# Reading a basis chunk as four partition-quarter loads of 32 KB contiguous pieces, with the mixed rows stored by eight transfers

## The chip, the core and the metric

The kernel runs on one core of a Trainium2 chip. The metric is the device time of one launch in microseconds (us); before the change the median of three runs is 3020.88 us (3019.12 to 3029.63).

## The reference, cut to what matters

The program is a chain of four graph layers with a residual and a layer norm after each, on 10000 nodes of width 512 and 5000 edges. The change touches only how the second layer's weights are made. That layer has, for each of two sublayers and each of two relations, a 512 x 512 weight that is a mix of 30 basis matrices:

```python
w = jnp.einsum('rb,bio->rio', att, basis)      # r = 2 relations, b = 30 bases, i = o = 512
x_j = x[col]
for r in range(NUM_RELATIONS):
    gate = jax.nn.sigmoid(x_j @ gate_w[r, :, 0])
    msgs.append(gate[:, None] * x_j @ w[r])
```

Two sublayers of 30 matrices of 1 MB are 60 MB that have to be read once, multiplied by 60 coefficients a sublayer, and reduced to 2 x 2 matrices.

## The kernel before

The kernel has two blocks, one after the other: `prepare` (here about the first 520 us) and `layers_block` (the rest). A barrier stands between them, so whatever makes `prepare` longer makes the launch longer.

`prepare` does three things at once. It sorts the edges by counting (VectorE builds one-hot matrices, TensorE multiplies them). It computes the first layer's product h = x W1 scaled by a column of `dinv`, in 79 node tiles: GpSimd loads a tile of x (L496) and stores a tile of h (L500), TensorE turns it (`turn`, L546) and multiplies it (`dense`, L555 to L557), ScalarE takes the high half (`take_high`, L451) and scales the result (`scale_h`, L458), VectorE takes the low half (L200). And it mixes the bases, in 64 chunks (`CHUNKS` = 32 for each of two sublayers).

A chunk lies in `bases[120, slot, 2048]` (two slots). Its 120 partitions are the 30 bases times four quarters of each matrix (`QUARTERS`, 128 matrix rows each), partition = 4 b + s, and chunk q takes 2048 numbers (8 KB) at the same place q of every quarter. SyncE issues it as one load (L679), after `mix_done` has told that the mix two chunks earlier has read the slot. TensorE's `mix(k)` (L537) waits for the load and for the copy of the mix before, and multiplies with a 120 x 32 coefficient matrix `factors`, whose nonzero places follow the partition order. The result has 8 useful rows (2 relations x 4 quarters) in each of four 32-partition groups j. ScalarE's `keep_mix(k)` copies it from PSUM to `mixed` (L439) and, at every odd k, waits for its own copy and issues the stores of the pair (L445): four transfers, one for each j, of 8 partitions x 2 chunks x 2 KB. `layers_block` reads these rows back as weights.

The order of the work is written out by hand, in each engine's program. Mixes 0 to 4 come before `count("S")`, 5 to 9 after it (L595 to L599), 20 of them in the look-up loop (odd t, L635; even t has a node tile), and from `at = 20` on two mixes come with three node tiles (`mixes_by`). ScalarE's order in the loop is: `scale_h(c-2)`, `take_high(c)`, then the `keep_mix` that fall to tile c (L466 to L471). ScalarE issues its DMAs from the same queue as its arithmetic, so the stores of a pair stand between the copy of the odd mix and the next `scale_h`. TensorE's `dense(c)` waits for `h_scaled` of the tile before (L552), as both use the one bank `ps_h`. On TensorE the order is `turn(c)`, `dense(c-1)`, then the mixes.

Of the kernel before, what the change touches and what calls it, by code (L numbers as in the profile page):

```python
# [9 lines left out]
RELATIONS, BASES = 2, 30  # L10
# [24 lines left out]
def prepare(nc, persist, src, dst, edge_type, edge_weight, mixed_w, att, basis, x, W1, h_rows):  # L35
# [14 lines left out]
    with ctx:  # L50
        def sb(name, shape, dt=F32):
            return ctx.enter_context(nc.sbuf_tensor(name, shape, dt))

        def sem(name):
            return ctx.enter_context(nc.semaphore(name))
# [86 lines left out]
        QUARTERS = 4  # L142
        K = BASES * QUARTERS
        CHUNK = 2048
        CHUNKS = DM // QUARTERS * DM // CHUNK
        bases = sb("bases", [K, 2, CHUNK])
        mixed = sb("mixed", [128, 2, 2, 512])
        factors = sb("factors", [K, 2, 32])
        factors_zeroed, factors_loaded = sem("factors_zeroed"), sem("factors_loaded")
        bases_loaded = [sem(f"bases_loaded{s}") for s in range(2)]  # L150
        mix_done, mix_copied = sem("mix_done"), sem("mix_copied")
        mix_stored = [sem(f"mix_stored{s}") for s in range(2)]
# [13 lines left out]
        def mixes_by(c):  # L166

            if c < ET // 2:
                return MIX_PLACE + c + 1
            return min(2 * CHUNKS, MIX_PLACE + ET // 2 + (2 * (c + 1 - ET // 2) + 2) // 3)  # L170
# [248 lines left out]
        @block.scalar  # L419
        def _(act):  # L420

            act.wait_ge(factors_zeroed, 1)
            with nc.allow_non_contiguous_dma(reason="60 coefficients a layer"):
                for layer in range(2):
                    for q in range(QUARTERS):
                        for rel in range(RELATIONS):
                            at = QUARTERS * rel + q
                            act.dma_start(factors[q:K:QUARTERS, layer, at:at + 1],
                                          att[layer][rel:rel + 1, :].rearrange("a b -> b a")).then_inc(factors_loaded, 16)

            view = [mixed_w[layer].rearrange("m (q c j n) -> m q c j n", c=2, j=4, n=512) for layer in range(2)]

            def keep_mix(k):

                slot, c = k // 2 % 2, k % 2
                if c == 0 and k >= 4:
                    act.wait_ge(mix_stored[slot], 64 * (k // 4))
                act.wait_ge(mix_done, k + 1)
                nc.scalar.activation(mixed[:, slot, c, :], ps_mix[:, :], ACT.Copy).then_inc(mix_copied, 1)  # L439
                if c == 1:  # L440
                    act.wait_ge(mix_copied, k + 1)
                    q = k % CHUNKS // 2
                    for j in range(4):
                        to = view[k // CHUNKS][:, q:q + 1, :, j, :].rearrange("m a c n -> m (a c) n")
                        act.dma_start(to, mixed[32 * j:32 * j + RELATIONS * QUARTERS, slot, :, :]).then_inc(mix_stored[slot], 16)  # L445

            def take_high(c):
                act.wait_ge(x_turned, c + 1)
                if c >= 2:
                    act.wait_ge(h_done, c - 1)  # L450
                nc.scalar.activation(xT_hi[:, c % 2, :], ps_xT[:, :], ACT.Copy).then_inc(x_high, 1)  # L451

            def scale_h(c):

                act.wait_ge(h_done, c + 1)
                if c >= 4:
                    act.wait_ge(h_stored[c % 4], 16 * (c // 4))
                nc.scalar.activation(h_tiles[:, c % 4, :], ps_h[:, 0:DH], ACT.Copy, scale=P.dinv[:, c:c + 1]).then_inc(h_scaled, 1)  # L458

            for k in range(MIX_PLACE):  # L460
                keep_mix(k)
                if k == MIX_PLACE - 2:
                    act.wait_ge(W1_loaded, 16)
                    nc.scalar.activation(W1_hi[:, :, :], h_tiles[:, :, :], ACT.Copy).then_inc(W1_high, 1)
            act.wait_ge(dve_steps, mark["node columns"])
            for c in range(NODE_STEPS):  # L466
                if c >= 2:
                    scale_h(c - 2)
                take_high(c)
                for k in range(mixes_by(c - 1), mixes_by(c)):  # L470
                    keep_mix(k)  # L471
            for c in range(NODE_STEPS - 2, NODE_STEPS):
                scale_h(c)
            for slot in range(2):
                act.wait_ge(mix_stored[slot], 64 * (2 * CHUNKS // 4))

        @block.gpsimd
        def _(pool):
# [51 lines left out]
        def _(pe):  # L530
            def mix(k):

                pe.wait_ge(bases_loaded[k % 2], 16 * (k // 2 + 1))
                if k:
                    pe.wait_ge(mix_copied, k)
                for j in range(4):
                    last = nc.tensor.matmul(ps_mix[32 * j:32 * j + 32, :], factors[:, k // CHUNKS, :],  # L537
                                            bases[:, k % 2, j * 512:(j + 1) * 512], start=True, stop=True)
                last.then_inc(mix_done, 1)
# [25 lines left out]
            def tiles_until(end):  # L565
                while at[0] < end:
                    tile(at[0])
                    for k in range(mixes_by(at[0] - 1), mixes_by(at[0])):
                        mix(k)
                    at[0] += 1  # L570
# [24 lines left out]
            for k in range(MIX_D):  # L595
                mix(k)
            count("S")
            for k in range(MIX_D, MIX_PLACE):
                mix(k)  # L599
# [37 lines left out]
            at = [ET // 2]  # L637
# [28 lines left out]
        @block.sync  # L666
        def _(sp):
            for n, a in enumerate((src, dst, edge_type)):
                sp.dma_start(raw_i[:, n, :], a.rearrange("(t p) -> t p", p=EP)).then_inc(raw_loaded, 16)
            sp.dma_start(raw_f[:, 2, :], edge_weight.rearrange("(t p) -> t p", p=EP)).then_inc(raw_loaded, 16)  # L670
            for a, out in ((dst, key_bc["D"]), (src, key_bc["S"]), (edge_type, low_bc)):
                sp.dma_start(out[:, 0:EDGES], a.partition_broadcast(128)).then_inc(bc_loaded, 16)

            view = [basis[layer].rearrange("b (s i) o -> (b s) (i o)", s=QUARTERS) for layer in range(2)]
            for k in range(2 * CHUNKS):
                if k >= 2:
                    sp.wait_ge(mix_done, k - 1)
                q = k % CHUNKS
                sp.dma_start(bases[:, k % 2, :], view[k // CHUNKS][:, q * CHUNK:(q + 1) * CHUNK]).then_inc(bases_loaded[k % 2], 16)  # L679


class Named:
# [1168 lines left out]
```

## Time and profile before

| | |
|---|---|
| median of three runs | 3020.88 us |
| profiled execution, its own time | 3023.25 us |
| its span, first to last instruction | 3021.4 us |
| TensorE matmul / weight load busy | 75% / 59% |
| VectorE / ScalarE / GpSimd busy | 65% / 42% / 40% |
| mean granted TensorE clock | 0.86 of full |
| bases: loads, size, issue to landing | 64, 960 KB, 9.4 us (median) |
| mixed rows: stores, size | 128, 32 KB |

The busy shares are means over twelve passes and a preparation with different limits, so they say little of the change. All that it touches lies before 500 us; what counts is who waits last in each stretch up to there. The page's slices are 75.5 us each, so these are the first seven.

### The profile page before, as it was taken

What the parts mean: (1) busy time and instruction counts of PE and PEld (TensorE: products, weight loads), DVE (VectorE), ACT (ScalarE), POOL (GpSimd) and SP (SyncE); (2) the same over time, 40 slices, a digit from 0 to 9 for tenths busy, and PEclk for the clock granted to TensorE, in tenths of its full rate; (3) what the DMA queues carried; (4) which work ended last, traced back from release to release, by engine and by line L of the source; (5) the groups of instructions that cost most, each with busy time, mean ns of one, the idle gap of its engine ahead of it and who ended that gap; (6) DMA issues with size and microseconds to landing.
All of it is one profiled execution on the core that took longest, in us unless ns stands there. A gap on an engine that the chain in (4) does not pass through costs nothing. (4 is left out here: it accounts for less than half of the span.)

```text
span 3021.4 us, 48701 instructions
## 1 busy us (share of the span) xinstructions
PE 2257.6 (75%) x11650; PEld 1785.9 (59%) x11650; DVE 1954.7 (65%) x4345; ACT 1258.9 (42%) x2360; POOL 1212.9 (40%) x1496
## 2 busy tenths in 40 slices
PE   5676576502799998979889979999709900399998
PEld 2355455301488886857668868888607700387886
DVE  7457231566577776868756644444598977666887
ACT  0222233523477776645545541111102255434776
POOL 3011222566555553767611122222000077534776
PEclk9797889555699998999989989999859955699999
DMA  7896786676566665877867762222004388655887
GB/s 218 203 246 168 233 240 179 205 230 200 162 204 203 201 200 183 149 142 146 147 219 245 246 213 84 84 89 88 28 0 147 132 259 255 196 167 190 276 269 230
DMA packets 278609, 549.52 MB, mean 182 GB/s; under 512 B 44092, under 2 KB 86720, under 8 KB 270200
## 3 DMA queue, kind: packets, MB, share of 16 engines
q1 hardware_dynamic: 210712, 398.05, 42.8%
q0 software_dynamic: 63152, 144.78, 19.9%
q10 hardware_dynamic: 4656, 5.64, 0.7%
q8 instruction: 38, 0.62, 0.1%
q14 instruction: 51, 0.42, 0.0%
HBM read 395.21 MB, written 193.50 MB: 195 GB/s over the span
## 5 line engine op out<-in xcount | busy, mean ns | idle before, releaser
L1227 PE MATMUL pM<-w_hi,xT_hi 128*128 128x512 f32 (+1 forms) x1766 | 737.8, 418 | 2.6 <-DVE xT_lo L1543 1.8
L1230 PE MATMUL pM<-w_hi,xT_lo 128*128 128x512 f32 (+1 forms) x1766 | 698.4, 395 | 0.0
L1229 PE MATMUL pM<-w_lo,xT_hi 128*128 128x512 f32 (+1 forms) x1766 | 694.5, 393 | 0.0
L1122 POOL DMA_INDIRECT rows<-rows_r,last_D x316 | 344.6, 1090 | 513.8 <-DMA rows_r<-rows 297.4
L1230 PEld LDWEIGHTS pM<-w_hi,xT_lo 128*128 128x128 f32 x1766 | 335.4, 190 | 77.4
L1227 PEld LDWEIGHTS pM<-w_hi,xT_hi 128*128 128x128 f32 x1766 | 336.9, 191 | 60.6 <-DVE xT_lo L1543 4.3
L1229 PEld LDWEIGHTS pM<-w_lo,xT_hi 128*128 128x128 f32 x1766 | 337.9, 191 | 57.5
L1215 PE MATMUL pT<-ident,rows 128*128 128x128 f32 x1112 | 164.9, 278 | 247.2 <-DMA rows<-rows_x,gather_D 199.2
L1190 POOL TENSOR_TENSOR rstd<-ve,half 128x1 f32<-128x1 f32 x316 | 204.9, 649 | 251.1 <-DVE ve L1635 247.0
L1215 PEld LDWEIGHTS pT<-ident,rows 128*128 128x128 f32 x1112 | 137.4, 143 | 280.7 <-issue 248.6
L1215 PE MATMUL pT<-ident,y 128*128 128x128 f32 x656 | 134.1, 325 | 212.0 <-ACT y L1424 207.7
L1469 ACT ACTIVATE rows<-y,nb,rstd 128x512 f32<-128x512 f32 x316 | 254.2, 806 | 85.5 <-DVE nb L1641 85.2
L1376 ACT ACTIVATE xT_hi<-pT 128x512 fp32r<-128x512 f32 (+1 forms) x237 | 125.1, 528 | 294.4 <-PE pT L1215 294.4
L1570 DVE TENSOR_TENSOR_SCAN scan<-same_run_D,scan,pT 128x128 f32<-128x128 f32 (+1 forms) x468 | 190.5, 462 | 83.6 <-PE pT L1215 69.6
L1215 PEld LDWEIGHTS pT<-ident,y 128*128 128x128 f32 x656 | 84.4, 160 | 251.3 <-issue 197.8
L1376 ACT ACTIVATE xT_hi<-scan 128x512 fp32r<-128x512 f32 x164 | 103.6, 631 | 310.0 <-PE pM L1230 282.3
L1624 DVE BATCH_NORM_STATS2 stats<-y 128x6 f32<-128x512 f32 x316 | 218.0, 690 | 0.2
L1122 POOL DMA_INDIRECT rows<-rows_x,gather_D x80 | 87.4, 1092 | 319.1 <-PE pT L1215 303.3
L1227 PE MATMUL pM<-w_hi,rT_hi 128*128 128x512 f32 x476 | 185.8, 390 | 0.0
L1230 PE MATMUL pM<-w_hi,rT_lo 128*128 128x512 f32 x476 | 185.7, 390 | 0.0
L1229 PE MATMUL pM<-w_lo,rT_hi 128*128 128x512 f32 x476 | 185.2, 389 | 0.0
L200 DVE TENSOR_TENSOR xT_lo<-ps_xT,xT_hi 128x512 fp32r<-128x512 f32 x79 | 54.6, 691 | 188.7 <-ACT xT_hi L451 188.3
(292 smaller groups left out, 4593.2 us busy)
## 6 DMA issues: line engine op xcount, KB each, us to landing
rows<-rows_x SPq DMA_DIRECT2D x316, 256.0 KB, 3.2
bases<-in_L_gnn_basis_dram SPq DMA_DIRECT2D x64, 960.0 KB, 9.4
rows_x<-rows SPq DMA_DIRECT2D x237, 256.0 KB
rows_r<-rows SPq DMA_DIRECT2D x80, 256.0 KB
low_bc<-in_x_dram POOLq DMA_DIRECT2D x79, 256.0 KB, 7.7
rows<-in_x_dram SPq DMA_DIRECT2D x79, 256.0 KB, 2.8
rows_a<-rows SPq DMA_DIRECT2D x79, 256.0 KB, 2.7
rows<-rows_a SPq DMA_DIRECT2D x79, 256.0 KB
```

The source lines that it names most:

```text
L200: nc.vector.tensor_tensor(xT_lo[:, c % 2, :], ps_xT[:, :], xT_hi[:, c % 2, :].bitcast(F32), ALU.subtract).then_inc(x_split, 1)
L1122: pool.indirect_dma_start(out=tile[:, ring.slot(p, step), 0:width], out_offset=None, in_=source, in_offset=bass.IndirectOffsetOnAxis(ap=ta ...
L1190: nc.gpsimd.tensor_tensor(rstd[:, s:s + 1], ve[:, s:s + 1], half[:, 0:1], ALU.pow).then_inc(rstd_ready.sem, 1)
L1215: last = nc.tensor.transpose(pT[:, s, k * 128:(k + 1) * 128], tile[:, k * 128:(k + 1) * 128], P.ident[:, :])
L1227: nc.tensor.matmul(dst[:, 0:width], hi[:, at], high_w(k), start=begin and k == 0, stop=False, skip_group_check=not begin)
L1229: nc.tensor.matmul(dst[:, 0:width], hi[:, at], low_w(k), start=False, stop=False, skip_group_check=not begin)
L1230: last = nc.tensor.matmul(dst[:, 0:width], lo[:, at], high_w(k), start=False, stop=k == k_tiles - 1, skip_group_check=not begin)
L1376: nc.scalar.activation(xT_hi[:, s2, 0:width], source, ACT.Relu if p == "N5" else ACT.Copy).then_inc(high.sem, 1)
L1469: nc.scalar.activation(outs[:, stored.slot(p, step), :], y[:, s, :], ACT.Identity, scale=rstd[:, s:s + 1], bias=nb[:, s:s + 1]).then_inc(f ...
L1570: last = nc.vector.tensor_tensor_scan(scan[:, s2, k * 128:(k + 1) * 128], side.same_run[:, bass.ds(step.number(0, 128), 128)], pT[:, s2, k ...
L1624: nc.vector.bn_stats(stats[:, s, :], y[:, s, :]).then_inc(bn_done.sem, 1)
```

## The change

The chunk's partitions are now ordered by quarter, then matrix (partition = 30 s + b), and "quarter" means something else: chunk q of a matrix is 32 KB that lie side by side, and s counts the four 8 KB pieces in it. Each chunk is read by four loads, one for each s, of 30 rows of 8 KB, the rows 1 MB apart. The amount is the same (120 rows of 8 KB), and so are the mixes. The semaphore of a chunk counts to 64. The coefficients go to consecutive partitions instead of every fourth. For the stores, the places in the mixed matrix follow the new order, and as a transfer takes only one relation (4 partitions), a pair of chunks is stored by eight transfers of 16 KB instead of four of 32 KB. The stored matrices are the same.

```diff
-                            act.dma_start(factors[q:K:QUARTERS, layer, at:at + 1],
+                            act.dma_start(factors[q * BASES:(q + 1) * BASES, layer, at:at + 1],
...
-            view = [mixed_w[layer].rearrange("m (q c j n) -> m q c j n", c=2, j=4, n=512) for layer in range(2)]
+            view = [mixed_w[layer].rearrange("(r a) n -> r (a n)", r=RELATIONS)
+                    .rearrange("r (q c s j n) -> r q j s c n", c=2, s=QUARTERS, j=4, n=512) for layer in range(2)]
...
-                    act.wait_ge(mix_stored[slot], 64 * (k // 4))
+                    act.wait_ge(mix_stored[slot], 128 * (k // 4))
...
                     for j in range(4):
-                        to = view[k // CHUNKS][:, q:q + 1, :, j, :].rearrange("m a c n -> m (a c) n")
-                        act.dma_start(to, mixed[32 * j:32 * j + RELATIONS * QUARTERS, slot, :, :]).then_inc(mix_stored[slot], 16)
+                        for rel in range(RELATIONS):
+                            at = 32 * j + QUARTERS * rel
+                            act.dma_start(view[k // CHUNKS][rel, q, j], mixed[at:at + QUARTERS, slot, :, :]).then_inc(mix_stored[slot], 16)
...
-                pe.wait_ge(bases_loaded[k % 2], 16 * (k // 2 + 1))
+                pe.wait_ge(bases_loaded[k % 2], 16 * QUARTERS * (k // 2 + 1))
...
-            view = [basis[layer].rearrange("b (s i) o -> (b s) (i o)", s=QUARTERS) for layer in range(2)]
+            view = [basis[layer].rearrange("b (q s i) o -> q b s (i o)", q=CHUNKS, s=QUARTERS) for layer in range(2)]
...
-                sp.dma_start(bases[:, k % 2, :], view[k // CHUNKS][:, q * CHUNK:(q + 1) * CHUNK]).then_inc(bases_loaded[k % 2], 16)
+                for s in range(QUARTERS):
+                    sp.dma_start(bases[s * BASES:(s + 1) * BASES, k % 2, :], view[k // CHUNKS][q][:, s, :]).then_inc(bases_loaded[k % 2], 16)
```

## Rows read from the trace of the kernel before

**Rows 1.** The page: the span, and DMA engines' busy tenths in 40 slices.
```profile
span 3021.4 us, 48701 instructions
...
DMA  7896786676566665877867762222004388655887
```

**Rows 2.** Waits of TensorE, 45 to 104 us (total us, times, longest).
```profile
PE ps_mix L537 <- DMA bases<-in_L_gnn_basis_dram: 24.3, 7, 5.3
```

**Rows 3.** Timeline, 45 to 104 us (start us, us, what, idle before and releaser).
```profile
57.59 1.93 PE L537 MATMUL ps_mix<-bases,factors 120*32 120x512 f32 x8 [2.90 <-DMA bases<-in_L_gnn_basis_dram]
...
60.21 1.35 ACTq L445 DMA_DIRECT2D rows_mixed<-mixed  x4
62.29 0.20 PEld L537 LDWEIGHTS ps_mix<-bases,factors 120*32 120x32 f32 x8 [4.50 <-DMA bases<-in_L_gnn_basis_dram]
```

**Rows 4.** Windows (length, busy us of PE, PEld, DVE, ACT, POOL; clock, DMA share, GB/s).
```profile
12.00:18.00 6.00, 0.00 (x0) 0.00 (x0) 5.97 (x2) 1.28 (x1) 0.00 (x0) 1.00 0.98 413
58.00:62.00 4.00, 1.52 (x8) 0.00 (x0) 3.45 (x2) 0.60 (x1) 4.00 (x1) 1.00 0.90 213
...
147.00:195.00 48.00, 34.56 (x297) 23.95 (x290) 24.50 (x104) 12.28 (x24) 8.60 (x16) 0.96 0.97 246
...
403.00:493.00 90.00, 67.91 (x461) 49.26 (x460) 14.53 (x22) 28.57 (x56) 22.73 (x43) 0.91 0.96 255
```

**Rows 5.** Tile mixed, whole run: the stores, and who waited behind them.
```profile
L445 ACTq DMA_DIRECT2D rows_mixed<-mixed x128: 270/320/1483, 49.2 to 494.9; - x128
...
  ACT low_bc L458: 42.1, 27
```

**Rows 6.** Timeline of the look-up loop, 159 to 165 us.
```profile
160.06 1.32 ACTq L445 DMA_DIRECT2D rows_mixed<-mixed  x4
...
161.49 0.47 ACT L458 ACTIVATE low_bc<-ps_h,dinv 128x256 f32<-128x256 f32 x1 [1.46 <-issue]
...
162.10 0.36 PE L555 MATMUL ps_h<-W_hi,xT_hi 128*128 128x256 f32 x1 [1.79 <-ACT low_bc L458]
...
164.76 1.06 PE L537 MATMUL ps_mix<-bases,factors 120*32 120x512 f32 x8 [0.63 <-DMA bases<-in_L_gnn_basis_dram]
```

**Rows 7.** Windows from one store group to the next in the look-up loop.
```profile
115.00:125.31 10.31, 7.96 (x76) 5.66 (x74) 6.12 (x26) 3.12 (x6) 2.15 (x4) 1.00 0.91 230
...
148.42:160.06 11.64, 8.08 (x75) 5.64 (x73) 6.13 (x27) 3.02 (x6) 2.15 (x4) 1.00 0.97 238
...
195.66:207.31 11.65, 10.05 (x75) 7.39 (x73) 6.12 (x26) 3.12 (x6) 2.15 (x4) 0.75 0.95 245
```

**Rows 8.** Waits of TensorE: 310 to 400 us, then 400 to 495 us.
```profile
PE ps_xT L546 <- DMA low_bc<-in_x_dram: 21.5, 1, 21.5
...
PE ps_h L555 <- ACT low_bc L458: 21.2, 17, 3.1
...
PE ps_mix L537 <- DMA bases<-in_L_gnn_basis_dram: 0.3, 1, 0.3
```

**Rows 9.** Windows from one store group to the next, after 400 us.
```profile
405.28:416.89 11.61, 8.60 (x64) 6.03 (x64) 2.08 (x3) 4.05 (x8) 3.22 (x6) 1.00 0.97 267
416.89:429.67 12.78, 9.97 (x64) 7.44 (x64) 2.08 (x3) 4.08 (x8) 3.24 (x6) 0.87 0.97 255
...
441.94:456.78 14.84, 10.99 (x66) 8.34 (x64) 2.07 (x3) 4.08 (x8) 3.22 (x6) 0.77 0.91 240
```

**Rows 10.** Timeline around two store groups after 400 us.
```profile
416.89 1.33 ACTq L445 DMA_DIRECT2D rows_mixed<-mixed  x4
...
418.94 0.36 PE L555 MATMUL ps_h<-W_hi,xT_hi 128*128 128x256 f32 x1 [2.15 <-ACT low_bc L458]
...
441.94 2.49 ACTq L445 DMA_DIRECT2D rows_mixed<-mixed  x4
...
445.15 0.55 PE L555 MATMUL ps_h<-W_hi,xT_hi 128*128 128x256 f32 x1 [3.09 <-ACT low_bc L458]
```

**Rows 11.** Tile bases, whole run: the loads' issues (ns), and issue to landing.
```profile
L679 SPq DMA_DIRECT2D bases<-in_L_gnn_basis_dram x64: 324/325/851, 4.1 to 480.5; - x64
...
DMA to landing us min/median/max: 6.7/9.4/28.7
```

More of the change, by code:

```diff
@@ L474, in _ @@
             for slot in range(2):
-                act.wait_ge(mix_stored[slot], 64 * (2 * CHUNKS // 4))
+                act.wait_ge(mix_stored[slot], 128 * (2 * CHUNKS // 4))
         @block.gpsimd
```

## The prediction, made before the changed kernel was run

> **What bounds the kernel now.** The page comes first, for the slices: the loads and stores that change all lie before 500 us, in the preparation block, and there the DMA engines are busy seven to nine tenths [rows 1]. So the whole question is what sets the pace of the first 520 us. I then read TensorE's waits stretch by stretch, since TensorE's program strings mixes and node tiles together, and after them the windows from one group of stores to the next, which give the cadence of the loop. Three kinds of stretch come out.
>
> From 45 to 104 us the mixes stand nearly alone and TensorE waits 24.3 us for bases [rows 2]. Two mixes follow at 57.59 and 62.29, 4.70 us apart [rows 3], while the core moves 213 GB/s, though broadcasts of one row reach 413 GB/s at the same busy share [rows 4]. The base stream is the bound, and it runs at half of what the DMA engines can do. I take this to come from the address pattern, which is what the change alters.
>
> From about 131 to 207 us, in the look-up loop, the DMA engines are 0.97 busy at 246 GB/s [rows 4], and each mix waits a little for its load (0.63 us in the case shown) [rows 6]. A pair of chunks takes 11.64 us, and still takes 11.65 us where TensorE is at the lower clock for half of the time and 2 us busier [rows 7]: TensorE's own work is not the bound here. Where the load stream is not yet behind, the same pair takes 10.31 us [rows 7].
>
> After 400 us TensorE waits 21.2 us for ScalarE's scale (L458) and 0.3 us for bases [rows 8]. The DMA engines are 0.96 busy as well [rows 4], but nobody waits for them: the bound is the chain mix, copy, four store issues, scale, dense.
>
> **The stores, first part of the change.** A pair's four issues take 1.32 us on ScalarE, 0.32 us each [rows 5, 6]. Eight of half the size take, at the same price each (the loads of 960 KB cost 0.325 us, so size doesn't set it [rows 11]), 2.64 us: 1.32 us more, with 0.27 us each at the low end (+0.84) and with something like the 2.49 us of one disturbed group as a sign of the high end [rows 10]. In ScalarE's queue the next scale_h and take_high stand behind them; 27 of the 32 groups have a scale waiting behind them, 42.1 us in all [rows 5]. For the scale, TensorE's dense waits: 1.79 us in the look-up loop [rows 6] and 2.15 us after 400 us [rows 10]. So the added issues are on TensorE's path. By stretch:
> - 45 to 104 us, 5 groups: nothing. ScalarE stands idle for the next mix; a group of 1.35 us from 60.21 ends at 61.56, before the next mix begins at 62.29, and with eight it ends at 62.9, before that mix has a result [rows 3].
> - 104 to 131 us, 2 groups: TensorE's chain is the bound, 2 x 1.32 = 2.6 us.
> - 131 to 207 us, 6 groups: the chain would take 10.31 + 1.32 = 11.63 us against the stream's 11.64 [rows 7]. Zero; the base loads hide it. If that cover is gone it costs 6 x 1.32 = 7.9.
> - 207 to 262 us, 4 groups, partly beside long VectorE sorting work: 2 exposed, 2.6 us.
> - 262 to 400 us, 7 groups: the same chain, cut by waits for sorting and one of 21.5 us for an x tile, queued with broadcasts [rows 8]. Those waits don't hide the delay of a tile, as the broadcasts are issued when the tiles have come so far; one group may be absorbed, 6 x 1.32 = 7.9 us.
> - 400 to 495 us, 8 groups, all exposed: 8 x 1.32 = 10.6 us.
>
> Sum 23.7 us (bounds: the last stretch alone at the low price, 8 x 0.84 = 7; all 27 at 1.32, 36).
>
> **The clock** comes on top. After a wait of 2.15 us some pairs already fall to the lower level: 12.78 us with a granted clock of 0.87, against 11.61 us at 1.00 [rows 9], 1.17 us more. The trace has one trial of the change: at 441.94 the four issues took 2.49 us instead of 1.32 (almost what eight will take), TensorE waited 3.09 us instead of 2.15, its next matmul took 0.55 us instead of 0.36 [rows 10], and the pair took 14.84 us, at 0.77 [rows 9]. That is 3.23 us over the clean pair for 1.17 us of issuing. One case is no rule: of the about 18 exposed groups I let a few more than now fall, 4 x 1.17 = about 4 us. Ends: 0, and 8 x (3.23 - 1.17) = 16 us.
>
> **The loads, second part.** SyncE issues four times 0.325 us instead of once [rows 11]; the last of the four is 0.98 us later than the first. A quarter chunk of 0.25 MB at 213 GB/s is 1.15 us of transfer [rows 4], longer than the 0.325 us to the next issue, so the engines don't run dry: zero; if it weren't covered, 0.98 us on each of the eight mixes before 104 us, 8 us. SyncE has no other work there. SyncE's burst now overlaps the start of ScalarE's issues, which it didn't; no row shows that overlap, so 0 to 1 us a group, which is in the range only.
>
> The rate of the stream is the open quantity. Each load still asks for 8 KB pieces, and pieces of different matrices with the same place in each, a multiple of 1 MB apart; the four neighbouring 8 KB pieces are asked for one after another by successive loads, not together. So at any moment the addresses in flight are spread much as before. I take no change, the row nearest in kind being the stream itself (213 GB/s alone [rows 4]). Bounds: up to the 413 GB/s of the broadcast rows, and down by a quarter or so.
>
> The Trainium skill ("DMA: Bandwidth & Descriptors", section "Latency and other measured facts") speaks here against the change: copies with rows a large power of two apart slow down, 207 GB/s at a pitch of 512 KiB and 164 at 2 MiB. The pitch inside a load goes from 256 KB to 1 MB. By that rule the stream would lose up to a fifth, the case of the third rival. The trace has one pitch only, and there the stream is at 213 GB/s alone [rows 4].
>
> Coefficients, semaphore counts, mixes and the reading back of the weights cost what they did: zero.
>
> **The sum.** 23.7 + 4 = about 28 us on the profiled execution of 3023.25, or 3021.4 of span: 3051. The median of the runs is 2.4 us under the profiled execution: 3048.6. I say 3048.
>
> **Rivals.**
> 1. *The stream gets faster, and the stores pay it back.* If a chunk's bytes come at near 413 GB/s, the 4.70 us between mixes before 104 us shrink to about 3.2. The quickest load lands in 6.7 us [rows 11], 4.6 of them transfer (0.98 MB at 213 GB/s), so 2.1 are fixed; with 2.4 of transfer and 1.93 of mix [rows 3] a slot's round is 6.4 us, and there are two slots. That is 8 x 1.5 = 12 us. In the look-up loop nothing more comes, since the chain with eight issues takes 11.63 anyway. 3048 - 12 = 3036, and down to 3025 with the low price of an issue.
> 2. *Faster than before.* The same fast stream, and the issues of small stores hidden: then the first stretch gives 12 us and the six to eight pairs of the look-up loop fall from 11.64 to 10.31, another 8 to 10: 3000. It decides from the point where a group of eight costs under about 1.8 us on ScalarE. Against it: 324 ns minimum for a load [rows 11], 270 for a store [rows 5], and the 42.1 us of waits behind just four [rows 5].
> 3. *The stream gets slower by a fifth.* Then 4.70 becomes 5.9 before 104 us, 8 x 1.2 = 9; in the look-up loop two chunks more expensive by 1.2 each, 2.4 on 11.64 for 6 to 8 pairs, 17; after 400 us the DMA engines, busy 0.97 of 11.61 us [rows 9], need 13.7 against the chain's 12.9, 8 x 0.8 = 6. Together 32 more: 3080. For it: the share of 0.96 leaves no room. Against it: pieces and their size don't change.
> 4. *Nothing exposed but the last stretch, or even that hidden:* 3028, the stores' issues being covered by DMA stretches longer than I think.
>
> **Chances.** The forecast, 3036 to 3062, has 0.50; rival 1, 0.14; rival 2, 0.08; rival 3, 0.18 (with worse than a fifth in it, up to 3095 and beyond); rival 4, 0.10. A measurement of this kernel can tell about 0.5%, 15 us, from no change: under 3006 is faster, 3006 to 3036 the same. Faster has rival 2, 0.08; the same has rival 4, about half of rival 1 and a bit of the forecast's lower edge, 0.20; slower the rest, 0.72. Range: down to rival 4 and half of rival 1, up through rival 3: 3020 to 3090.
>
> **What will show it.** In the profile after: groups of eight stores of about 2.6 us on ScalarE, "waited behind them" by L458 near 27 times 2.9 = 78 us instead of 42.1; TensorE's wait for L458 after 400 us some 10 us higher; store group to store group about 12.9 us there with the clock granted, 11.6 in the look-up loop. The stream: GB/s between two mixes before 104 us, 213 if it is unchanged, and the distance of those mixes, 4.7 us. The forecast is wrong if TensorE's wait for bases falls or rises by more than some 8 us, if the eight issues cost much less than 2.6 us, or if the lower clock becomes the rule after 400 us.

## The result, and the profile after

The changed kernel takes 3067.34 us (median of 4 runs, 3060.82 to 3072.49) against 3022.86 us for the kernel before on the same chip (3019.12 to 3029.63): 1.0141 times as long, interval 1.0125 to 1.0157. It is 44.5 us slower, where 27 had been forecast. The profiled execution took 3072.49 us, 49.2 more than the profiled one of before, so the traces below show a loss some 5 us larger than the medians do.

The page of the changed kernel: its span and the 40 slices of the DMA engines, as in [rows 1].

```profile
span 3070.7 us, 49021 instructions
...
DMA  7787588567656665786867763222103478655887
```

Windows of the changed kernel (columns as in [rows 4]): the preparation block and the rest, a stretch between mixes, the stretch of 18 chunks from the copy of chunk 15 to that of chunk 33, two pairs of the look-up loop from one store group to the next, and one pair after 400 us.

```profile
1.00:575.00 574.00, 369.67 (x2438) 261.34 (x2438) 243.52 (x445) 117.13 (x224) 108.39 (x173) 0.82 0.74 196
575.00:3070.00 2495.00, 1908.62 (x9212) 1541.65 (x9212) 1711.43 (x3899) 1140.95 (x2136) 1100.17 (x1318) 0.86 0.60 175
...
58.00:62.00 4.00, 0.68 (x4) 0.00 (x0) 3.29 (x2) 0.60 (x1) 4.00 (x1) 1.00 0.94 207
...
144.92:268.11 123.19, 89.74 (x617) 61.21 (x618) 67.81 (x193) 28.56 (x57) 20.39 (x38) 0.81 0.83 214
...
119.44:132.43 12.99, 9.43 (x76) 7.10 (x74) 6.12 (x26) 3.12 (x6) 2.15 (x4) 0.87 0.73 185
158.74:171.57 12.83, 9.54 (x76) 6.28 (x74) 6.12 (x26) 3.12 (x6) 2.15 (x4) 0.87 0.86 224
...
439.63:454.02 14.39, 9.98 (x64) 7.44 (x64) 2.08 (x3) 4.08 (x8) 3.22 (x6) 0.88 0.87 228
```

The same two kinds of stretch in the kernel before:

```profile
1.00:526.00 525.00, 344.77 (x2438) 241.34 (x2438) 243.55 (x445) 117.48 (x224) 108.38 (x173) 0.86 0.79 214
526.00:3021.00 2495.00, 1912.84 (x9212) 1544.61 (x9212) 1711.06 (x3899) 1141.43 (x2136) 1104.14 (x1318) 0.86 0.60 175
...
135.05:243.44 108.39, 78.05 (x616) 55.29 (x616) 66.76 (x190) 28.74 (x57) 20.41 (x38) 0.92 0.97 247
```

The layers take 2495 us both times, with the same instructions in them, so the whole loss lies in the preparation block. There VectorE, ScalarE and POOL do the same work, TensorE is busy 25 us longer at a lower clock (0.82 for 0.86), and the DMA engines are on the average *less* busy, 0.74 for 0.79. (An average over the block doesn't clear the stream of loads; the experiments ask that.) In the 18 chunks from chunk 15 to 33 the loss is 14.8 us, at a clock of 0.81 for 0.92. The pairs that took 10.31 us, and 11.64 with a late stream [rows 7], take 12.99 and 12.83.

Waits of TensorE in the changed kernel from 45 to 575 us (total us, times, longest):

```profile
PE ps_h L557 <- ACT low_bc L460: 100.6, 54, 3.8
PE ps_mix L539 <- DMA bases<-in_L_gnn_basis_dram: 29.7, 7, 6.5
...
PE ps_xT L548 <- DVE xT_lo L200: 4.9, 4, 2.2
```

The same waits in the kernel before, 45 to 530 us:

```profile
PE ps_h L555 <- ACT low_bc L458: 61.1, 54, 3.2
PE ps_mix L537 <- DMA bases<-in_L_gnn_basis_dram: 33.9, 17, 5.3
PE ps_xT L546 <- DVE xT_lo L200: 13.5, 9, 4.0
```

The wait for ScalarE's scale grows by 39.5 us. The waits for bases change places: all 29.7 us now lie before 104 us, in 7 waits (24.3 before, [rows 2]), and none are left in the look-up loop, where the loads come in time because TensorE has become slower than they are. The waits for VectorE shrink by 8.6 us, covered by the same delay. From these rows: 39.5 us of waiting and 24.9 more busy time of TensorE in the block (369.67 less 344.77), less 4.2 and 8.6, is 51.6 us, for the 49 by which the block is longer.

The timeline of the changed kernel shows one store group (columns as in [rows 3]; compare [rows 6]).

```profile
132.43 2.97 ACTq L447 DMA_DIRECT2D rows_mixed<-mixed  x8
...
135.45 0.47 ACT L460 ACTIVATE low_bc<-ps_h,dinv 128x256 f32<-128x256 f32 x1 [3.05 <-issue]
136.07 0.36 PE L557 MATMUL ps_h<-W_hi,xT_hi 128*128 128x256 f32 x1 [2.98 <-ACT low_bc L460]
...
139.19 1.41 PE L539 MATMUL ps_mix<-bases,factors 120*32 120x512 f32 x8
...
158.74 2.89 ACTq L447 DMA_DIRECT2D rows_mixed<-mixed  x8
161.73 0.47 ACT L460 ACTIVATE low_bc<-ps_h,dinv 128x256 f32<-128x256 f32 x1 [3.02 <-issue]
162.35 0.36 PE L557 MATMUL ps_h<-W_hi,xT_hi 128*128 128x256 f32 x1 [2.95 <-ACT low_bc L460]
```

Eight issues take 2.9 us, the scale behind them begins at once, and TensorE's dense waits 2.95 us for it, 1.16 more than the 1.79 of [rows 6]. Then comes what was not in the sum: 3 us later the mix takes 1.41 us instead of the 1.06 of [rows 6]. The granted clock of such a pair is 0.87: of the two levels, 2.4 and 1.2 GHz, TensorE is at the lower one for about a quarter of it. Other pairs are lower still; from 119 us on none is above 0.89, where the kernel before had 11 of 26 at 1.00.

The tile mixed of the changed kernel, as in [rows 5]:

```profile
L447 ACTq DMA_DIRECT2D rows_mixed<-mixed x256: 247/325/669, 49.0 to 544.7; - x128
...
  ACT low_bc L460: 82.2, 27
```

And its tile bases, as in [rows 11]:

```profile
L682 SPq DMA_DIRECT2D bases<-in_L_gnn_basis_dram x256: 322/403/1621, 3.7 to 528.7; - x128
...
DMA to landing us min/median/max: 3.1/5.4/27.2
```

27 groups still have a scale waiting behind them, now for 82.2 us instead of 42.1. The median issue on ScalarE costs what it did (325 ns for 320), but a group of eight takes about 2.9 us, some more than the 2.64 forecast; on SyncE the median grew from 325 to 403 ns.

Where the loss arises, by the start of ScalarE's copy of certain chunks:

| stretch (chunks) | before, us | after, us | loss, us | forecast |
|---|---|---|---|---|
| to chunk 9 | 93.39 | 98.69 | 5.3 | 0 |
| 9 to 15 | 41.66 | 46.23 | 4.6 | 2.6 |
| 15 to 33 | 108.39 | 123.19 | 14.8 | 2.6 |
| 33 to 47 | 146.69 | 154.81 | 8.1 | 7.9 |
| 47 to 63 | 103.18 | 118.78 | 15.6 | 10.6 |

The forecast column has the issues alone; 4 us for the clock came on top without a place.

### The profile page after: what moved, and what is told of

Its sections match the earlier page's. It is cut to its first block and busy times, and to the rows that moved or that the text cites. A ratio compares the mean times of both kernels' runs of the same rounds, so it can differ in the third digit from the quotient of the medians.

```text
span 3070.7 us, 49021 instructions
## 1 busy us (share of the span) xinstructions
PE 2278.3 (74%) x11650; PEld 1803.0 (59%) x11650; DVE 1955.1 (64%) x4345; ACT 1258.1 (41%) x2360; POOL 1209.0 (39%) x1496
## 5 line engine op out<-in xcount | busy, mean ns | idle before, releaser
L502 POOL DMA_DIRECT2D rows_h<-low_bc x79 | 43.1, 545 | 368.1 <-ACT low_bc L460 368.1
L557 PE MATMUL ps_h<-W_hi,xT_hi 128*128 128x256 f32 x316 | 112.3, 355 | 100.7 <-ACT low_bc L460 100.6
```

The costliest lines, as they stand in the source:

```text
L557: nc.tensor.matmul(ps_h[:, 0:DH], xT_hi[:, c % 2, cut], W1_hi[:, k, :], start=k == 0, stop=False)
```

## Experiments

Theory A: the issues on ScalarE cost their time on the path, and the longer waits cost clock. Rival B: the new loads slow the stream. Once these loads had cost time by themselves, B was split: C says that their number does it, D that their addresses do. Theory P, formed after contiguous reading gained nothing, says that the partitions a load writes set its rate. All medians are compared with the kernel before on the same chip. The ratios and their intervals, as recorded, are not simply the quotients of these medians: for the stores alone the medians differ by 35.3 us and the ratio means 40, for the loads alone 18.2 and 22.

**Each part alone.** The stores alone: the kernel before with eight stores, each for one relation's four rows.

```diff
-    to = view[k // CHUNKS][:, q:q + 1, :, j, :].rearrange("m a c n -> m (a c) n")
-    act.dma_start(to, mixed[32 * j:32 * j + RELATIONS * QUARTERS, slot, :, :])...
+    for rel in range(RELATIONS):
+        at = QUARTERS * rel
+        to = view[k // CHUNKS][at:at + QUARTERS, q:q + 1, :, j, :].rearrange("m a c n -> m (a c) n")
+        act.dma_start(to, mixed[32 * j + at:32 * j + at + QUARTERS, slot, :, :])...
```

> The kernel before with one part of the change alone: each pair of mixes is stored by eight transfers of 4 partitions instead of four of 8, to the same places; the loads are as before. Theory A (the added issues stand in ScalarE's queue ahead of the scale, TensorE's dense waits for it, and the longer wait drops TensorE's clock) expects nearly the whole loss here: 3060 us, 37 to 45 over before, ScalarE's groups of eight at 2.8 us, waits behind them near 80 us. Theory B (the four loads or their addresses carry a large part, as the 5 us lost before 104 us suggest) expects 3040 us or less.

Measured: 3060.67 us against 3025.42, 1.0132 (1.0105 to 1.0159), 35.3 us more. Waits of TensorE, 45 to 560 us, then the window of the 18 chunks from 15 to 33:

```profile
PE ps_h L557 <- ACT low_bc L460: 97.9, 54, 3.9
PE ps_mix L539 <- DMA bases<-in_L_gnn_basis_dram: 25.8, 7, 6.7
```

```profile
141.59:261.08 119.49, 86.96 (x616) 59.56 (x616) 66.97 (x192) 28.90 (x56) 20.45 (x38) 0.83 0.86 222
```

The wait for the scale (97.9 us) and the clock (0.83) are near those of the changed kernel (100.6 us and 0.81). This part alone brings most of the loss. In the stretches of the table above it loses 1.7, 4.9, 11.1, 7.6 and 14.3 us.

The loads alone: the four new loads a chunk, with the four stores of before.

```diff
-    sp.dma_start(bases[:, k % 2, :], view[k // CHUNKS][:, q * CHUNK:(q + 1) * CHUNK])...
+    for s in range(QUARTERS):
+        sp.dma_start(bases[s * BASES:(s + 1) * BASES, k % 2, :], view[k // CHUNKS][q][:, s, :])...
```

> The changed kernel with the four stores a pair of the kernel before (8 partitions, 32 KB each, to the places of the kernel before, so the mixed rows lie in the wrong order in memory; the work is the same). Theory A expects 3023 to 3029 us, the loss before 104 us (about 5 us) at the most. Theory B expects 3040 us or more. The stream between two mixes before 104 us stays at 213 GB/s in both.

Measured: 3043.57 us, 1.0074 (1.0048 to 1.0101), 18.2 us more. Its waits of TensorE, 45 to 550 us, and the 18 chunks:

```profile
PE ps_mix L537 <- DMA bases<-in_L_gnn_basis_dram: 44.0, 22, 5.3
PE ps_h L555 <- ACT low_bc L458: 65.2, 55, 3.7
```

```profile
133.89:250.02 116.13, 79.15 (x616) 54.61 (x615) 66.84 (x190) 28.71 (x57) 20.40 (x38) 0.91 0.96 230
```

The loads are no free part: TensorE waits 10 us more for bases, and the DMA engines, as busy as before (0.96 for 0.97), move 230 GB/s for 247. By stretch they lose nothing up to chunk 15 (-1.0 and -0.1 us), then 7.7, 4.6 and 11.0 us. The two parts alone add up to 53.5 us and together make 44.5 (61.8 and 48.4 in the traces, up to chunk 63): each delay partly covers the other. Only up to chunk 9 is it the other way, 5.3 us together for 1.7 and -1.0 alone; what does that is open.

**The stores off ScalarE's queue.** The kernel before, its four stores issued by SyncE two loads later.

```diff
-                if c == 1:
-                    act.wait_ge(mix_copied, k + 1)
-                    ...
-                        act.dma_start(to, mixed[...])...
+                m = k - 2
+                if m >= 0 and m % 2 == 1:
+                    sp.wait_ge(mix_copied, m + 1)
+                    ...
+                        sp.dma_start(to, mixed[...])...
```

> The kernel before with its four stores a pair moved from ScalarE's queue to SyncE's, behind the next chunk's load. Theory A expects that TensorE's waits for the scale fall by about 27 x 1.3 = 35 us, of which the stretch from 131 to 207 us gives nothing back (the load stream at 11.6 us a pair), so some 20 us less than before plus a few of clock: 2995 us. Theory B has no reason for a gain: 3021 us. If a load now waits behind the stores in SyncE's queue, the wait for bases rises instead.

Measured: 3019.60 us, 0.9986 (0.9972 to 1.0001): nothing, where much had been expected. Its waits, 45 to 530 us:

```profile
PE ps_mix L529 <- DMA bases<-in_L_gnn_basis_dram: 68.2, 33, 5.3
...
PE ps_h L547 <- ACT low_bc L450: 22.7, 53, 0.9
```

38 us of waiting for the scale are gone and 34 us of waiting for bases have come. The stream is a second bound close behind the chain, also after 400 us, where the wait for bases is 12.9 us now and was 0.3 [rows 8].

The same move in the changed kernel, its eight stores issued by SyncE:

```diff
-                            act.dma_start(view[k // CHUNKS][rel, q, j], mixed[at:at + QUARTERS, slot, :, :])...
+                            sp.dma_start(to_view[m // CHUNKS][rel, m % CHUNKS // 2, j], mixed[...])...
```

> The changed kernel with its eight stores a pair issued by SyncE instead of ScalarE; nothing else differs. If the stores cost time only because they stand ahead of the scale in ScalarE's queue, and the four loads cost 18 us by themselves, this is 3043 us, 24 less than the changed kernel, TensorE's waits for the scale fall from 100 to about 23 us and the wait for bases rises over 44. If eight small stores cost something wherever they are issued (in the DMA engines, or now ahead of SyncE's next loads), it stays above 3055 us.

Measured: 3042.52 us against 3026.86, 1.0056 (1.0038 to 1.0074). Its waits, 45 to 550 us:

```profile
PE ps_mix L530 <- DMA bases<-in_L_gnn_basis_dram: 80.0, 32, 7.6
...
PE ps_h L548 <- ACT low_bc L451: 21.2, 52, 0.9
```

Of the changed kernel's 44.5 us, 15.7 stay, about what the loads cost alone. The eight stores cost through ScalarE's queue; by being small or many they cost nothing that these runs can tell.

**The clock by itself.** Ten matmuls whose result nobody reads (fill = 10) fill TensorE's wait in 9 tiles of the look-up loop, first in the changed kernel, then in the kernel with the eight stores alone.

```diff
+    for _ in range(fill):
+        nc.tensor.matmul(ps_sort[:, 0:512], oh_lo["D"][:, 0, :], ...)
```

> The changed kernel with ten idle-filling matmuls (128 x 512, bf16, into a bank that nothing reads) ahead of the dense product in the nine tiles of the look-up loop that follow a group of stores. They change no wait, but keep TensorE busy in it. If the clock is a term of its own, store group to store group there falls from 12.9 to 14.0 us to about 11.7 and the whole by 9 x 1.5 = 13 us against the changed kernel, to 3054 us. If the distance is set by the issues and the DMA engines alone, it stays at 3067 us or gets longer.

Measured: 3064.85 us, 1.0154 (1.0126 to 1.0182): 2.5 us less than the changed kernel, and not to be told from it. The wait for the scale falls from 100.6 to 81.9 us, but that for bases rises from 29.7 to 39.3: behind the clock stands the slowed stream. So the trial was repeated on the faster stream of single loads.

> The kernel before with eight stores a pair, and the ten filling matmuls in the nine tiles of the look-up loop that follow a group of stores. With the changed loads the filling gave only 2.5 us. If that was because the changed load stream (12.9 us a pair) stood behind the clock, then here, with the single loads (12.0 us a pair), the look-up loop falls from 13.3 us a pair to 12.0, and the whole by 9 x 1.3 = 11 us, to 3050 us. If the clock is no term of its own, it stays at 3060.

Measured: 3052.56 us against 3025.64, 1.0083 (1.0066 to 1.0100), where the stores alone gave 1.0132. The 18 chunks:

```profile
138.04:245.79 107.75, 89.57 (x686) 59.09 (x686) 66.97 (x192) 29.10 (x56) 20.41 (x38) 0.95 0.93 247
```

They take 107.75 us at a clock of 0.95 for 119.49 at 0.83, with 70 matmuls more, as seven of the nine filled tiles lie in this stretch: 11.7 us less, and no more than the 108.39 us of the kernel before with its four stores. One pair from store group to store group, with the filling and then without it:

```profile
150.28:161.67 11.39, 10.11 (x86) 6.59 (x84) 6.13 (x26) 3.12 (x6) 2.15 (x4) 1.00 0.94 254
```

```profile
156.05:169.95 13.90, 10.52 (x76) 7.25 (x73) 6.13 (x26) 3.11 (x6) 2.15 (x4) 0.75 0.79 210
```

All nine pairs with the filling have a clock of 1.00 and take 11.37 to 11.96 us, 103.4 together, where the same nine pairs without it take 118.9. The prediction had 11.63 for this chain. So the price of the chain was right, the stream would have covered it, and what the stores lose in this stretch is the lower clock, a term of its own of 1.7 us a pair. Part of the gain is lost again: the stretch from chunk 33 to 47, behind the filled tiles, takes 4.5 us longer.

**What of the loads costs.** The kernel before with each load cut in four by partitions, its addresses unchanged:

```diff
+    for part in range(4):
+        at = slice(30 * part, 30 * (part + 1))
+        sp.dma_start(bases[at, k % 2, :], view[k // CHUNKS][at, q * CHUNK:(q + 1) * CHUNK])...
```

> The kernel before with one thing changed: each chunk's load is cut into four, of 30 of the 120 partitions each; the addresses, the partition order and the four stores are as before. The run with the changed loads alone lost 18 us, with its load stream moving 230 GB/s instead of 247 at a DMA share of 0.96. Theory C (the number of loads does it) expects the same here: 3039 to 3044 us, 230 GB/s in the look-up loop and a pair of chunks in 12.9 us. Theory D (the addresses do it: 32 KB side by side, rows of a load 1 MB apart) expects 3021 to 3027 us and 247 GB/s.

Measured: 3043.78 us, 1.0060 (1.0043 to 1.0077), 18.1 us more, as much as the four new loads. Its 18 chunks:

```profile
134.08:252.13 118.05, 81.72 (x617) 56.16 (x617) 67.38 (x191) 28.82 (x56) 20.42 (x38) 0.88 0.97 224
```

The converse, the new addresses (32 KB side by side) in one load:

```diff
-            view = [basis[layer].rearrange("b (s i) o -> (b s) (i o)", s=QUARTERS) ...]
+            view = [basis[layer].rearrange("b (q s i) o -> q b s (i o)", q=CHUNKS, s=QUARTERS) ...]
-                sp.dma_start(bases[:, k % 2, :], view[k // CHUNKS][:, q * CHUNK:(q + 1) * CHUNK])...
+                sp.dma_start(bases[:, k % 2, :], view[k // CHUNKS][q])...
```

> The other half: the addresses of the change with one load a chunk (partition = 4 b + s as before, each matrix read as 32 KB side by side, 30 of them 1 MB apart). The stores are those of the kernel before, so the mixed rows lie in the wrong order in memory; the work is the same. Theory C expects the time of the kernel before, 3021 to 3027 us, and 247 GB/s in the look-up loop. Theory D expects 3039 to 3044 us and 230 GB/s. Were the side by side reading good for the stream, it would show here alone: over 260 GB/s and under 3015 us.

Measured: 3035.64 us, 1.0027 (1.0015 to 1.0039), and its load's issue:

```profile
L679 SPq DMA_DIRECT2D bases<-in_L_gnn_basis_dram x64: 835/836/1048, 4.1 to 488.9; - x64
```

A load of this form costs SyncE 0.84 us to issue instead of 0.325, which may be its whole loss. Four loads cost 18 us with the old addresses as with the new: cutting a load in four is enough to explain what the new loads cost (C). To the addresses (D) are left 10 us at most. The medians ask for none of them; the traces leave 4 us, all behind chunk 47, where the four new loads lose 11.0 us and the cut ones 5.4.

**What holds the stream at half rate.** The kernel before, each chunk one contiguous 960 KB of the basis:

```diff
-            view = [basis[layer].rearrange("b (s i) o -> (b s) (i o)", s=QUARTERS) ...]
+            view = [basis[layer].rearrange("b i o -> (b i o)").rearrange("(q p n) -> q p n", q=CHUNKS, n=CHUNK) ...]
```

> The kernel before, with each chunk read as 960 KB that lie side by side in memory (120 rows of 8 KB, in the order of memory), which mixes wrong numbers; amount, partitions, load count and stores are as before. If the addresses 256 KB apart are why the stream runs at 213 GB/s before 104 us, it rises there toward the 400 GB/s of the broadcasts, TensorE's wait for bases of 24 us falls under 12, and the time to 3000 us or less. If the 8 KB pieces themselves are slow, nothing changes: 3021 us, 213 GB/s.

Measured: 3026.34 us, 1.0002 (0.9992 to 1.0011). A window of 13 us early in the mixes, then the one of [rows 4]:

```profile
49.00:62.00 13.00, 3.87 (x16) 0.40 (x16) 12.29 (x5) 1.32 (x3) 13.00 (x1) 1.00 0.93 216
58.00:62.00 4.00, 1.63 (x8) 0.00 (x0) 3.40 (x2) 0.60 (x1) 4.00 (x1) 1.00 0.88 201
```

Contiguous reading gains nothing, so the prediction's reason for the half rate, the address pattern, falls. What remained was where the bytes go. Two kernels ask this: the loads of before cut into partitions 0 to 89 and 90 to 119, and contiguous loads of 128 rows into 128 partitions.

```diff
+                for at in (slice(0, 90), slice(90, K)):
+                    sp.dma_start(bases[at, k % 2, :], view[k // CHUNKS][at, q * CHUNK:(q + 1) * CHUNK])...
```

> The kernel before with each chunk's load cut into two, of partitions 0 to 89 and 90 to 119. The run with memory-contiguous chunks left the stream at its old speed, so the source addresses don't set it. Theory P (the destination partitions do: at one moment several DMA engines write into partitions that share a way into the on-chip memory, and 90 + 30 rows spread them better than 120) expects the two mixes before 104 us to come closer, 4.7 us down to about 4.0, the wait for bases there from 24 to under 20 us, and 3010 us. Theory C (each further load costs something: three more cost 18 us) expects 3027 to 3033 us and no faster stream. The Trainium skill's page on the on-chip memory (SBUF, State Buffer; Door 1: The DMA port swizzle) gives 16 ports of 8 partitions each, which is the form of theory P.

```diff
-        bases = sb("bases", [K, 2, CHUNK])
+        bases = sb("bases", [128, 2, CHUNK])
-                sp.dma_start(bases[:, k % 2, :], view[k // CHUNKS][:, q * CHUNK:(q + 1) * CHUNK])...
+                sp.dma_start(bases[:, k % 2, :], view[k // CHUNKS][128 * (q % 30):128 * (q % 30 + 1), :])...
```

> As the run with memory-contiguous chunks, but each load has 128 rows for 128 partitions instead of 120 (1024 KB instead of 960, the last 8 partitions are not used in the mix, the numbers mixed are the wrong ones). Theory P expects the rate between mixes before 104 us to go from 213 GB/s to over 320, so that the larger load lands sooner (under 6 us at the least), and the time under 3005 us. If something else holds the 8 KB pieces at 213 GB/s, the load takes 1/15 longer and the time is 3030 us or more.

Measured: the two loads 3017.18 us against 3027.65, 0.9964 (0.9954 to 0.9975); the 128 partitions 2997.49 us, 0.9900 (0.9881 to 0.9920). The window from 49 to 62 us, in the kernel before, with two loads, then with 128 partitions:

```profile
49.00:62.00 13.00, 3.87 (x16) 0.41 (x16) 12.34 (x5) 1.37 (x3) 13.00 (x1) 1.00 0.94 224
```

```profile
49.00:62.00 13.00, 4.89 (x24) 0.61 (x24) 12.23 (x5) 1.26 (x3) 13.00 (x1) 1.00 0.93 244
```

```profile
49.00:62.00 13.00, 8.05 (x46) 2.88 (x46) 12.49 (x5) 2.11 (x4) 13.00 (x1) 1.00 0.92 318
```

With the DMA engines equally busy they move 224 GB/s into 120 partitions, 244 into 90 and then 30, and, where the source is contiguous, 216 into 120 and 318 into 128. Between the contiguous kernels only the rows and partitions of a load differ. The loads' DMA queue in this window, with 120 and then with 128 partitions (packets, MB, share of the 16 engines' time):

```profile
q1 hardware_dynamic: 371, 2.67, 88.6%
```

```profile
q1 hardware_dynamic: 537, 3.88, 86.2%
```

A packet takes 0.50 us in the mean with 120 partitions and 0.33 us with 128. With 120, mostly 15 packets are under way at once, and with 128 mostly 16. An idle engine is a sixteenth of the rate and not a third of it, so it is the slower packets that make the difference.

**A kernel that beats both.** The two loads a chunk and, as further up, the stores issued by SyncE:

```diff
+                    for at in (slice(0, 90), slice(90, K)):
+                        sp.dma_start(bases[at, k % 2, :], view[k // CHUNKS][at, q * CHUNK:(q + 1) * CHUNK])...
...
+                        sp.dma_start(to, mixed[32 * j:32 * j + RELATIONS * QUARTERS, m // 2 % 2, :, :])...
```

> The same two loads a chunk, and the four stores of a pair issued by SyncE instead of ScalarE. With the stores moved alone the time stayed (3020 against 3025), because the load stream was then the bound. If theory P gives a faster stream, both limits fall here: 2995 us or less. If it does not, this is 3025 to 3035 us, with more wait for bases than the 68 us of the moved stores alone.

Measured: 3013.26 us, 0.9942 (0.9920 to 0.9964). It leaves out nothing and gains 14.4 us on the kernel before, less than expected. Its wait for bases, 45 to 530 us:

```profile
PE ps_mix L529 <- DMA bases<-in_L_gnn_basis_dram: 59.7, 32, 5.4
```

That is 8.5 us less than with the stores moved alone (68.2), and still the largest wait: the stream with two loads a chunk is only a little faster, and stays the bound.

## Why the prediction was right or wrong

- **Direction and mechanism: right.** The issues on ScalarE delay the scale and TensorE's dense, shown by the stores alone (35.3 us) and by moving them away (44.5 falls to 15.7).
- **Price of an issue: nearly right.** 0.325 us each (median of the 256 stores), and 82.2 us waited behind them for 78 forecast. But a group took 2.9 us and not 2.64; over the 18 exposed groups that is, as an estimate, 5 us that the sum lacks.
- **Clock, 4 us: the step that failed most.** I let a few of 18 exposed groups fall to the lower level. From 119 us on no pair had the full clock: the three shown have 0.87 or 0.88, and the 18 chunks from 15 to 33 together 0.81. The disturbed group of [rows 10] was a fair sample of what came, not a curiosity. With the stores alone and the clock held, 11.7 us come back between chunks 15 and 33, where the stores had lost 11.1. The prediction named this as what would make it wrong, but after 400 us only; it held from 119 us on.
- **Cover by the load stream, 131 to 207 us, zero: failed, through the clock.** The balance of 11.63 against 11.64 us was right by itself: with the clock held the pairs take 11.37 to 11.96. The chain at the lower clock takes 12.8 to 14.0, and the cover is 11.64 long; the stretch from chunk 15 to 33 lost 14.8 us instead of 2.6. I should have priced a term hidden by a margin of 0.01 us with the clock's term in it.
- **The loads, zero: failed.** Four cost 18 us by themselves. I had looked for a cost before 104 us, from uncovered issues, bounded at 8 us; there the loads alone lost nothing, and the 5.3 us of the changed kernel up to chunk 9 come only with both parts. The cost lies in the look-up loop and after it, where the DMA engines are 0.97 busy: more loads carry fewer bytes at the same busy share, which I didn't look for. In the whole change part of it is covered by the chain, which is why 27 forecast and 44.5 measured are no further apart.
- **After 400 us, only the chain bounds: half right.** Taking the stores off ScalarE gained nothing, as the stream was waiting there, and the new loads alone lost 11.0 us from chunk 47 to 63. With the chain longer still it mattered little for the whole: 15.6 us for 10.6 forecast, and the stores alone lose 14.3 of them.
- **The half rate as a matter of addresses: wrong**, though the forecast of an unchanged rate didn't rest on it: 207 GB/s between mixes for 213. Rivals 1 and 2 needed a faster stream and so didn't come; rival 4 neither.
- **Rival 3, a slower stream by the row pitch:** the Trainium skill ("DMA: Bandwidth & Descriptors", section "Latency and other measured facts") has copies between HBM tensors at 207 GB/s with rows 512 KiB apart and at 164 with rows 2 MiB apart. An estimate from these two figures is a stream slower by up to a fifth. Here four loads with rows 1 MB apart took 3043.57 us and four with rows 256 KB apart 3043.78; single loads differ by 10 us at most (3035.64 with 1 MB between matrices, 3026.34 contiguous, 3025.64 before). The measurement decides: this rule isn't what loses the time. The rival also has a slip in its sum: by a fifth, the DMA engines would need 14.1 us after 400 us, and not 13.7.

## What to carry to other kernels

A DMA's issue on a compute engine's queue has two prices: its own time for whoever waits behind it, and, where it lengthens TensorE's waits from 1.8 to 3 us, the lower clock, here as large again in places. Where two chains are within a few per cent of each other, price both ends with every term before calling one hidden, and expect no gain from relieving one alone. Before rearranging what a stream reads, change its source addresses, its number of loads and its partitions one at a time: here the last two mattered most, and cutting a load in four cost 0.6% where cutting it in two at another place gained 0.4%.

## What the runs showed of the hardware

- **The partitions that a load writes change its rate.** Loads of 120 partitions ran at 216 GB/s and of 128 at 318, from equally contiguous sources at a DMA share of 0.93 and 0.92, and a packet took 0.50 us for 0.33. The Trainium skill ("SBUF — State Buffer", section "Door 1: The DMA port swizzle") states that a transfer's bandwidth depends on how many of 16 ports its partitions reach, eight partitions to a port. By that count 120 partitions reach all sixteen, so the count alone doesn't give 216 here. That with 120 rows several engines meet on one port at a time, and with 128 they don't, would fit, but is argued and was not shown. Other numbers of partitions in one load were not run.
- **More loads carry fewer bytes at the same busy share, in the look-up loop:** 247 GB/s with one, 230 and 224 with four (share 0.96 to 0.97). From 49 to 62 us, with little else under way, four carry what one does, 224 GB/s. Whether it is a price for each load or the 30 partitions of each stays open; the issue's own growth, 325 to 403 ns, is no part of the DMA engines' time.
- **TensorE's clock fell in every pair of the changed kernel from 119 us on,** with waits of 2.9 us and more in the pairs looked at, where the kernel before, with waits of 1.79 and 2.15 us in the pairs shown, kept the higher level throughout 11 of 26 pairs. A pair took 11.39 us at the higher level and 13.90 with half of its time at the lower. Useless matmuls in the wait, ninety in nine pairs, took the kernel with eight stores from 3060.67 to 3052.56 us.
